# Attention groups in another order: the next group's queries and keys first, and the low parts of the queries by one GpSimd difference and four masked ScalarE copies

**Profiler page.** The page is one execution under the profiler, slowest core; times in us unless marked ns, Lnnn a source line. Parts: engine busy times, 40 slices in busy tenths (PEclk is TensorE's granted clock), DMA queues, the critical chain, the costliest instruction groups (busy, mean ns, idle before and its releaser), DMA issues. The chain is left out here.

```text
span 1898.7 us, 42605 instructions
## 1 busy us (share of the span) xinstructions
PE 1694.0 (89%) x16282; PEld 1387.9 (73%) x16282; DVE 1050.5 (55%) x3448; ACT 829.9 (44%) x1250; POOL 658.5 (35%) x823
## 2 busy tenths in 40 slices
PE   4998889888865999999999999999999798896778
PEld 3666656655544898899999999999999665664666
DVE  3776745566665665545334544444343356655775
ACT  2554535445421434443444444444444355553443
POOL 2333332234433443446344364333544212121000
PEclk9999978899875999999999999999999789897899
DMA  4000000000002000010000100000000000000000
GB/s 151 3 2 3 2 12 7 12 7 2 2 1 78 1 1 1 0 51 1 1 0 1 51 1 1 0 2 1 1 0 1 23 7 13 6 1 2 6 18 22
DMA packets 18711, 23.58 MB, mean 12 GB/s; under 512 B 1648, under 2 KB 15472, under 8 KB 17520
## 3 DMA queue, kind: packets, MB, share of 16 engines
q1 hardware_dynamic: 18544, 21.28, 3.4%
HBM read 19.18 MB, written 2.10 MB: 11 GB/s over the span
## 5 line engine op out<-in xcount | busy, mean ns | idle before, releaser
L1211 ACT ACTIVATE moe_HT<-ps,moe_B 128x512 f32<-128x512 f32 x512 | 340.7, 691 | 372.4 <-PE ps L1128 371.7
L1141 PEld LDWEIGHTS ps<-moe_W,moe_HT 128*128 128x128 f32 x4096 | 477.6, 192 | 15.5 <-DVE moe_ACC L1306 5.7
L1141 PE MATMUL ps<-moe_W,moe_HT 128*128 128x128 f32 x4096 | 478.7, 275 | 4.0 <-DVE moe_ACC L1306 4.0
L1306 DVE SCALAR_TENSOR_TENSOR moe_ACC<-ps,moe_G,moe_ACC 128x128 f32<-128x128 f32 x384 | 107.9, 343 | 332.7 <-POOL moe_ACC L1387 200.7
L1126 PE MATMUL ps<-moe_XH,moe_WH 128*128 128x512 f32 x512 | 215.6, 421 | 0.0
L1127 PE MATMUL ps<-moe_XH,moe_WL 128*128 128x512 f32 x512 | 203.7, 398 | 0.0
L1128 PE MATMUL ps<-moe_XL,moe_WH 128*128 128x512 f32 x512 | 203.2, 397 | 0.0
L708 DVE TENSOR_REDUCE negm_a<-ps 128x8 bf16<-128x1024 f32 x128 | 156.3, 1221 | 84.4 <-PE ps L367 77.8
L1377 POOL TENSOR_TENSOR moe_ACC<-Y,moe_SG 128x512 f32<-128x512 f32 x32 | 33.3, 1040 | 463.0 <-DVE moe_SG L1294 450.7
L1387 POOL TENSOR_TENSOR moe_ACC<-moe_ACC,moe_TB 128x512 f32<-128x512 f32 x128 | 163.5, 1277 | 15.2 <-POOL moe_TB L1383 10.1
L614 ACT ACTIVATE PT_a<-ps 128x1024 f32<-128x1024 f32 x128 | 130.8, 1022 | 84.7 <-PE ps L409 81.5
(11 more groups left out here) (283 smaller groups left out, 3023.8 us busy)
## 6 DMA issues: line engine op xcount, KB each, us to landing
moe_W<-mw_d SPq DMA_DIRECT2D x6, 1024.0 KB, 5.8
w_first<-mw_d SPq DMA_DIRECT2D x2, 1024.0 KB, 5.7
CS_a<-ctx_d SPq DMA_DIRECT2D x8, 256.0 KB, 2.8
CS_b<-ctx_d SPq DMA_DIRECT2D x8, 256.0 KB, 2.9
out_d<-last_O SPq DMA_DIRECT2D x8, 256.0 KB, 2.2
moe_B<-mb_d SPq DMA_DIRECT2D x4, 256.0 KB, 6.8
rows<-rows_d SPq DMA_DIRECT2D x1, 896.0 KB, 6.9
const<-const_d SPq DMA_DIRECT2D x1, 670.0 KB, 4.0
```

The source lines that it names most:

```text
L1141: ins = pe.matmul(YB[:, e % 2, b * P:(b + 1) * P], HT[:, e % 2, c, b * P:(b + 1) * P], W2[:, l % 2, e, c, :], start=c == 0, stop=c == FC - 1)
L1211: act.activation(HT[:, e % 2, c, :], HB[:, c, :], ACT.Gelu, bias=B1[:, j:j + 1])\
L1306: ins = dve.scalar_tensor_tensor(out=seq(Y, g, b) if e == E - 1 else ACC[:, par, b:b + 1, :], in0=YB[:, e % 2, b * P:(b + 1) * P].unsqueez ...
```

**Starting point.**

- time, median of 3 runs (lowest to highest): 1894.02 us (1886.78 to 1899.46)
- the profiled execution: time, span: 1900.48 us, 1898.7 us
- busy share of the span: PE, DVE, ACT, POOL: 89%, 55%, 44%, 35%
- 100 to 160 us (phase 0): PE, DVE, ACT, POOL busy; granted clock: 52.40, 42.59, 29.95, 21.08 us of 60; 0.94
- 380 to 440 us (phase 1): the same: 51.79, 40.62, 31.38, 24.48 us of 60; 0.94
- 440 to 500 us (phase 1): the same: 50.94, 36.79, 26.16, 21.63 us of 60; 0.89
- 1600 to 1660 us (phase 2): the same: 53.85, 36.95, 31.78, 12.63 us of 60; 0.87
- 1000 to 1400 us (mixture layers): the same: 400.00, 180.04, 174.31, 179.68 us of 400; 1.00

**Task.**

```python
def _mha(q_in, kv_in, Wq, bq, Wk, bk, Wv, bv, causal):
    q = jnp.einsum('bsm,hmd->bhsd', q_in, Wq) + bq[:, None, :]
    k = jnp.einsum('bsm,hmd->bhsd', kv_in, Wk) + bk[:, None, :]
    v = jnp.einsum('bsm,hmd->bhsd', kv_in, Wv) + bv[:, None, :]
    scores = jnp.einsum('bhqd,bhkd->bhqk', q, k) / jnp.sqrt(jnp.asarray(H_DIM, q.dtype))
    if causal:
        scores = jnp.where(mask, scores, jnp.asarray(NEG, scores.dtype))
    attn = jax.nn.softmax(scores, axis=-1)
    o = jnp.einsum('bhqk,bhkd->bhqd', attn, v)
    return o.transpose(0, 2, 1, 3).reshape(bsz, sq, h * d)
...
sa = _mha(input, input, Wq1, bq1, Wk1, bk1, Wv1, bv1, causal=True)
out1 = _layernorm(sa @ Wo1 + bo1 + input, ln1_g, ln1_b)
ca = _mha(out1, encoder_out, Wq2, bq2, Wk2, bk2, Wv2, bv2, causal=False)
out1 = _layernorm(out1 + ca @ Wo2 + bo2, ln2_g, ln2_b)
ff = jax.nn.relu(out1 @ W_ff1 + b_ff1) @ W_ff2 + b_ff2
out = _layernorm(ff + out1, ln3_g, ln3_b)
```

**Change tried.** The work through `MA` is laid out anew over the units. `x` is transposed at 0, queries projected at 1, keys at 2, values still at 5; the output projection of the group before moves from 2 to 3, and the feed-forward turn, up and down steps from 0 to 3 to 4 to 7. The layer norms on VectorE and the scaling on GpSimd follow; the output of a group in phases 0 and 1 is scaled a group later. ScalarE writes the queries a second time, rounded, as `qF`; GpSimd makes `qD = qT - qF` once, and ScalarE makes each `QL` as a masked copy of `qD`, one per unit at 3 to 6. The heads `QH` come at 1, 3, 4 and 5. VectorE's `q_low` goes away. The core of the diff:

```diff
-        HEADS_AT = {5: (0, 1, 2), 6: (3,)} if ff else {4: (0,), 5: (1, 2), 6: (3,)}
+        HEADS_AT = {1: 0, 3: 1, 4: 2, 5: 3}
+        LOWS_AT = {3: 0, 4: 1, 5: 2, 6: 3}
...
 # TensorE, unit u of group g
-                    if u == 1 and not first:
...
+                    if u == 2 and not first:
+                        if not last:
+                            transpose_out(g - 1, 1 - par, s.q_ready, G0 + g + 2)
...
+                    if u == 4 and feed:
+                        ff_turn(g - 2, par, s.z_read, G0 + g)
+                    if u == 5 and feed:
+                        ff_up(g - 2, 0, s.yt_ready, g - 1)
...
                     less_maximum(g, u)
...
+                    if u == 0 and not last:
+                        transpose_x(g + 1, 1 - par)
+                    if u == 1 and not last:
+                        project_q(g + 1, 1 - par)
+                    if u == 2 and not last:
...
+                            project_k(g + 1, 1 - par, s.ot_ready, G0 + g)
+                    if u == 3 and not first:
+                        project_out(g - 1, not last)
+                    if u == 5 and not last:
+                        if feed:
+                            project_v(g + 1, 1 - par, s.relu, 2 * g - 3)
...
+                    if u == 7 and feed:
                         ff_down(g - 2)
-                    if u == 3 and not ff and not last:
-                        project_q(g + 1, 1 - par)
-                    if u == 4 and not last:
-                        project_k(g + 1, 1 - par)
-                    if u == 5 and not last:
-                        project_v(g + 1, 1 - par)
...
 # ScalarE
             def q_bias(g, par):
                 act.wait_ge(s.q_done, G0 + g + 1)
                 if some(G0 + g):
-                    act.wait_ge(s.ql_ready, G0 + g)
-                act.activation(qT[:, :], MA, ACT.Identity, bias=bq).then_inc(s.q_ready, 1)
+                    act.wait_ge(s.qd_ready, G0 + g)
+                act.activation(qT[:, :], MA, ACT.Identity, bias=bq)
+                act.activation(qF[:, :], MA, ACT.Identity, bias=bq).then_inc(s.q_ready, 1)
...
+            def q_lows(g, par, heads):
+                act.wait_ge(s.qd_ready, G0 + g + 1)
+                if some(U0 + UNITS * (g - 1)):
+                    act.wait_ge(s.st_done, U0 + UNITS * (g - 1))
+                for j in heads:
+                    ins = act.activation(QL[:, par, j, :], qD[:, :], ACT.Copy, scale=K.head[:, j:j + 1])
+                    if j == 3:
+                        ins.then_inc(s.ql_ready, 1)
...
                     if u in HEADS_AT and not last:
-                        q_heads(g + 1, 1 - par, HEADS_AT[u])
+                        q_heads(g + 1, 1 - par, (HEADS_AT[u],))
+                    if u in LOWS_AT and not last:
+                        q_lows(g + 1, 1 - par, (LOWS_AT[u],))
...
 # VectorE
-            def q_low(g, par, heads):
-                if some(U0 + UNITS * (g - 1)):
-                    dve.wait_ge(s.st_done, U0 + UNITS * (g - 1))
-                for j in heads:
-                    dve.wait_ge(s.qh_ready, 4 * (G0 + g) + j + 1)
-                    ins = dve.scalar_tensor_tensor(
-                        out=QL[:, par, j, :], in0=qT[:, :], scalar=K.head[:, j:j + 1],
-                        in1=QH[:, par, j, :].bitcast(F32), op0=ALU.mult, op1=ALU.subtract)
-                    if j == 3:
-                        ins.then_inc(s.ql_ready, 1)
...
-                    if u in (6, 7) and not last:
-                        q_low(g + 1, 1 - par, (2 * u - 12, 2 * u - 11))
...
             over_groups(dve, NG, body, LEAD)
+            if norm_out:
+                apply_output(NG - 2)
...
 # GpSimd
+            def q_difference(g):
+                pool.wait_ge(s.q_ready, G0 + g + 1)
+                if some(G0 + g):
+                    pool.wait_ge(s.ql_ready, G0 + g)
+                pool.tensor_tensor(qD[:, :], qT[:, :], qF[:, :].bitcast(F32), ALU.subtract).then_inc(s.qd_ready, 1)
...
+                if norm_out and some(g - 1):
+                    output(g - 2, par)
+                spread(g, par, 2)
+                if ff and some(g - 2):
+                    short_root(pool, s.lf, g - 3, tff, K.eps, K.power)
+                if not last:
+                    q_difference(g + 1)
+                    k_difference(g + 1, 1 - par)
...
             over_groups(pool, NG, body, LEAD)
+            if norm_out:
+                output(NG - 2, 0)
```

More of the change, by code:

```diff
@@ L206, in attention_tiles @@
         CT=sb("CT", [P, 2, GT], F32),
-        qT=sb("qT", [P, GT], F32),
+        qT=sb("qT", [P, GT], F32), qF=sb("qF", [P, GT], F32R), qD=sb("qD", [P, GT], F32),
         QH=sb("QH", [P, 2, 4, GT], F32R),
@@ L252, in attention @@
         QH, QL, kL, V, VE, negm, PT, OS = A.QH, A.QL, A.kL, A.V, A.VE, A.negm, A.PT, A.OS
+        qF, qD = A.qF, A.qD
         rden, On, OT, Z, Zn, tin, tout = A.rden, A.On, A.OT, A.Z, A.Zn, A.tin, A.tout
         LEAD = 4 if ff else 2
-        HEADS_AT = {5: (0, 1, 2), 6: (3,)} if ff else {4: (0,), 5: (1, 2), 6: (3,)}
+        HEADS_AT = {1: 0, 3: 1, 4: 2, 5: 3}
+        LOWS_AT = {3: 0, 4: 1, 5: 2, 6: 3}
         if ph == 0:
@@ L298, in transpose_ctx @@
                 pe.wait_ge(s.c_loaded[par], 8 * (C0 + n - par) + 16)
-                if some(G0 + n):
+                if ff and some(n - 3):
+                    pe.wait_ge(s.f_read, n - 3)
+                elif some(G0 + n):
                     pe.wait_ge(s.v_ready, G0 + n)
@@ L306, in transpose_x @@
                 wait_source(pe, n)
[L307 to L311, removed]
+                if cross:
                     pe.wait_ge(s.ct_ready, C0 + n + 1)
@@ L320, in project_q, with project_k, project_v @@
                 pe.wait_ge(s.xt_ready, G0 + n + 1)
-                if ff and some(n - 2):
-                    pe.wait_ge(s.f_read, n - 2)
                 pe.matmul(MA, W[:, 0, :], XT[:, par, :], start=True, stop=True).then_inc(s.q_done, 1)
-            def project_k(n, par):
-                pe.wait_ge(s.q_ready, G0 + n + 1)
+            def project_k(n, par, bank_read, count):
+                pe.wait_ge(bank_read, count)
                 pe.matmul(MA, W[:, 1, :], CT[:, par, :], start=True, stop=True).then_inc(s.k_done, 1)
-            def project_v(n, par):
-                pe.wait_ge(s.k_read, G0 + n + 1)
+            def project_v(n, par, bank_read, count):
+                pe.wait_ge(bank_read, count)
                 for b in range(GB):
@@ L442, in transpose_out, with project_out @@
                 ins.then_inc(s.o_transposed, 1)
-            def project_out(g):
+            def project_out(g, follows_k):
                 pe.wait_ge(s.ot_ready, G0 + g + 1)
-                if ff and some(g) and not (isinstance(g, int) and g == NG - 1):
-                    pe.wait_ge(s.relu, 2 * g - 1)
+                if follows_k:
+                    pe.wait_ge(s.k_read, G0 + g + 3)
                 for b in range(GB):
@@ L478, in _ @@
             project_q(0, 0)
-            project_k(0, 0)
-            project_v(0, 0)
+            project_k(0, 0, s.q_ready, G0 + 1)
+            project_v(0, 0, s.k_read, G0 + 1)
             begin_rounded(0, 0)
@@ L500, in body @@
                         transpose_ctx(g + 1, 1 - par)
-                    if u == 1 and not first:
[L502 to L505, removed]
+                    if u == 2 and not first:
+                        if not last:
+                            transpose_out(g - 1, 1 - par, s.q_ready, G0 + g + 2)
+                        elif ff:
+                            transpose_out(g - 1, 1 - par, s.f_read, g - 2)
                         else:
                             transpose_out(g - 1, 1 - par, s.v_ready, G0 + g + 1)
[L508 to L512, removed]
-                        project_q(g + 1, 1 - par)
+                    if u == 4 and feed:
+                        ff_turn(g - 2, par, s.z_read, G0 + g)
+                    if u == 5 and feed:
+                        ff_up(g - 2, 0, s.yt_ready, g - 1)
+                    if u == 6 and feed:
+                        if last:
+                            ff_up(g - 2, 1, s.relu, 2 * g - 3)
+                        else:
+                            ff_up(g - 2, 1, s.v_ready, G0 + g + 2)
                     less_maximum(g, u)
@@ L517, in body @@
                         turn_output(*sequence_before(g, u))
-                    if u == 0 and feed:
-                        if last:
-                            ff_turn(g - 2, par, s.v_ready, G0 + g + 1)
-                        else:
[L523 to L530, removed]
-                        ff_down(g - 2)
-                    if u == 3 and not ff and not last:
-                        project_q(g + 1, 1 - par)
-                    if u == 4 and not last:
-                        project_k(g + 1, 1 - par)
-                    if u == 5 and not last:
-                        project_v(g + 1, 1 - par)
+                    if u == 0 and not last:
```

(89 more changed lines are left out.)

**After the run.** New time over old: 0.9408, so faster.

The kernel after takes 1783.12 us (median; 1780.65 to 1785.07) against 1896.74 us of the kernel before (median of four runs, one more than in the table above): 113.6 us less, a ratio of 0.9408 with a 95% interval of 0.9369 to 0.9448. The profiled execution has a span of 1781.0 us, 117.7 us less than before.

The account below looks back on a forecast made before the run. It took TensorE, fed by the other engines, to bound the attentions: 54 us of waits removed less 15 and 4 us gave 35 us, plus 4 us for the clock; predicted 1855 us, range 1828 to 1887 us.

Parts of the forecast that it names:

- the clock: TensorE's granted clock, 0.87 to 0.94 in the table: fewer stalls may lift it, adding 4 us to the gain.
- The waits that go: TensorE's waits at the change of groups for the queries' last low and high parts: 54 us over 24 groups, removed.
- About 15 us given back by ScalarE: Three attentions: ScalarE's exponentials stand behind the low copies in order, costing 0.6 us in each of 24 groups.
- The rival to slower: First low copy waits for GpSimd's difference, holds the next exponential: 72 us over 24 groups, about 1916 us; slower 0.09.
- Ends of the first two attentions longer by 4 us together: Later output norms lengthen the ends of the first two phases by an estimated 4 us together.

**Why the prediction was wrong.**

The kernel was forecast to become 39 us faster (54 us of waits gone, 15 and 4 us given back, 4 us added for the clock) and take 1855 us, in a range that began at 1828 us. It took 1783.12 us, 113.6 us less. The direction was right, and so was the wait that was to go. The size was not: the clock was put at 4 us and gave some 54 us, two thirds of the miss, and the two terms taken off again hardly came.

**The main cause.** The change makes the next group's queries two to three units earlier, so that TensorE no longer stands still at a change of groups until the low and high parts of the queries are there. TensorE lost 58.6 us of idle time, and 59.1 us of busy time with it, most of that because the idle stretches had also halved its clock behind them. With the new order alone, VectorE making the low parts as before, the kernel took 1794.67 us: 102.1 of the 113.6 us. With everything as after but the four low parts late again, it took 1878.08 us and the clock fell again.

**The step that failed: the clock, "a few microseconds; I add 4 us".** In the attentions TensorE does the same work in 54.2 us less busy time, and the late low parts account for most of that: with the kernel before left in its order and the wait for them merely filled with useless matrix products, the same real work took TensorE 46.6 us less, and the kernel became 31.7 us faster though nothing came earlier. The term could have been sized from the profile before. Its mean granted clock was 0.98 over 210 us of the first attention, 0.90 over 250 us of the second and 0.89 over 215 us of the third. The share missing from 1.00, taken over these lengths, is an estimate of what the low clock costs: 0.02 x 210 + 0.10 x 250 + 0.11 x 215 = 52.9 us. It is a little high for these stretches, since TensorE was also idle for part of them. The prediction had such numbers (0.87 to 0.94 over 60 us each) and took them for a small effect.

The Trainium skill's page "TensorE: Matmul & The Clock Gate", section "HAM oscillation — how this bites in real kernels", tells of a loop whose every pass ends in a wait, so that the next pass starts at half the clock, and prices that at half of the throttled time. The trace agrees: the granted clock was 1.00 or 0.50, it was 0.50 behind each wait of 3.7 us in the second attention, and half of the throttled time is what the sum above counts.

**The waits that go, 54 us.** Right. Idle time fell by 58.6 us, and no wait for `QL` or `QH` is left.

**About 15 us given back by ScalarE,** because its exponentials stand behind the low copies. Wrong, it was near nothing. ScalarE took on 67.3 us (829.9 to 897.2 us busy) and the new waits are small: 4.1 us for the rounded second copy of the queries, where 2.4 us stood for the first, and 4.9 us against 3.3 us for the copies of the outputs. TensorE's waits for the exponentials fell from 8.2 to 5.4 us. The rival to slower, that the low copies hold the exponentials behind GpSimd's difference, hardly occurs: ScalarE waited for that difference 4.7 us in all, in four places, all in the first two attentions.

**Ends of the first two attentions longer by 4 us together.** Not borne out. From the last exponential of the first attention to the first of the second took 25.4 us before and takes 26.0 us. From the last exponential of the second to the first large expert product took 67.6 us before (542.4 to 610.0 us) and takes 62.7 us (471.9 to 534.6 us). With the same end of the phase, the kernel with the new order alone and the one with the low parts late took 66.2 us there, so only a microsecond or two of the 4.9 us are sure. The rows of the second end, two of the kernel before and two of the kernel after (min, median and max ns, first and last start):

```profile
L614 ACT ACTIVATE PT_a<-ps x128: 1015/1023/1027, 37.9 to 542.4; 128x1024 f32<-128x1024 f32 x128
L1126 PE MATMUL ps<-moe_XH,moe_WH x512: 387/395/776, 610.0 to 1483.0; 128*128 128x512 f32 x171
```

```profile
L626 ACT ACTIVATE PT_a<-ps x128: 1015/1024/1030, 38.3 to 471.9; 128x1024 f32<-128x1024 f32 x128
L1140 PE MATMUL ps<-moe_XH,moe_WH x512: 387/395/774, 534.6 to 1404.2; 128*128 128x512 f32 x171
```

**Who makes the low parts.** By itself, in the old order, the GpSimd difference with four ScalarE copies gave 49.4 us: the wait for the low parts fell from 36.3 to 8.0 us, the 18.0 us for the high parts stayed, and behind the second copy the key projection waited for 8.9 us where it had waited for 2.4 us. On top of the new order it gives at most 11.5 us (1794.67 against 1783.12 us), and how much of that is its own stays open: idle time is the same, and of the 11.2 us of busy time between the two profiles only 7.1 lie in the attentions (from the first exponential to the last of the second, and in the third).

**What to carry to other kernels.**

Where one engine sets the time and its granted clock is below 1.00 in a stage, price the clock first: one less the mean clock, times the stage's length, is an upper estimate of what the idle stretches cost beyond their own length. Here a wait that came back once per group was worth twice what the table of waits says. To take such a wait away, try making the late operand earlier before making it cheaper: here the order alone gave nine tenths of the gain.

**What the runs showed of the hardware.**

- The clock fell behind shorter waits too. In the last attention of the kernel before, a wait of 1.57 us for the low parts, which ended 3.5 us after one of 1.00 us for the high parts, was followed by a clock of 0.50 (1600 to 1603 us). In the first attention, waits of 1.2 to 1.3 us behind such of 0.9 to 1.0 us were not (1.00 from 160 to 260 us). In the second attention a wait of 0.83 us behind one of 0.65 us was (0.50 from 308.5 to 312 us). So the length of these waits alone does not tell where the clock falls, and what does stays open.
- Part of the long wait in the second attention was VectorE working slowly. One low part took 0.73 us at best and 1.75 us at worst, and two of them 3.27 us in a row while GpSimd worked on tiles of the same size:

```profile
439.25 1.26 POOL L887 TENSOR_TENSOR Fn<-Fn,rows 128x512 f32<-128x512 f32 x1
439.45 3.27 DVE L697 SCALAR_TENSOR_TENSOR QL_a<-qT_a,const,QH_a 128x512 fp32r<-128x512 f32 x2
440.59 1.59 POOL L890 TENSOR_TENSOR Fn<-Fn,rows 128x512 f32<-128x512 f32 x1
```

The Trainium skill's page "SBUF — State Buffer", section "SBUF: two separate sides", says that VectorE and GpSimd share a pair of ports, which one instruction holds for its whole length. The rows agree as far as they go. With the new order alone one low part still took up to 1.77 us, and nobody waited for it.
